# Gathering the 1250-row table from memory and looking up five equal tables in one phase, in a recommendation kernel

### What does this kernel compute?

```python
e = jnp.stack([tbl_0[ids[:, 0]], tbl_1[ids[:, 1]], ..., tbl_25[ids[:, 25]]], axis=1)   # 2048 x 26 x 32
x1 = jnp.einsum('bik,bjk,hij->bhk', e, e, W1) + b1[None, :, None]                      # 128 x 26 x 26
x2 = jnp.einsum('bik,bjk,hij->bhk', x1, e, W2) + b2[None, :, None]                     # 128 x 128 x 26
z = jnp.sum(jnp.concatenate([x1, x2], axis=1), axis=-1)
h = jnp.concatenate([z, dense_ctx], axis=1)
h = jnp.maximum(h @ W_top1 + b_top1, 0.0)
h = jnp.maximum(h @ W_top2 + b_top2, 0.0)
y = h @ W_top3
```

### What was edited?

Table 25 leaves the tables held in SBUF and is gathered by GpSimd like the large ones, so a tile has 21 gathers and five small tables, all of 1000 rows. The ten one-hot instructions and ten matmuls a tile for it go. The lookup of a tile is one phase of 40 matmuls, behind bank 5 of a tile (the eight-chunk phase stood behind bank 2, the ten-chunk phase behind bank 5), and one addition of the parts, ahead of a tile's second half. The eight one-hots of a tile, which all stood in its first half, are divided four and four between the halves.

```diff
-ROWS8, ROWS10 = 1000, 1250
-TABLES8, TABLES10 = (9, 12, 16, 17, 23), (25,)
-N8, N10 = len(TABLES8), len(TABLES10)
-NSMALL = N8 + N10
+SMALL_ROWS = 1000
+SMALL_TABLES = (9, 12, 16, 17, 23)
+NSMALL = len(SMALL_TABLES)
 LARGE = FIELDS - NSMALL
...
-        LOOK8_AFTER, LOOK10_AFTER = 2, 5
+        LOOK_AFTER = 5
-        ONEHOTS = PER8 + PER10
+        ONEHOTS = PER
...
-            def find_eight(i, q, more, buf, a, onehots=later_onehots):
+            def find_row(i, q, more, buf, a, onehots=later_onehots):
 
                 if a == 0 and onehots is later_onehots:
 
-                    wait_for(dve, look_done, through(i, q, 2, 2 * more - 1))
+                    wait_for(dve, look_done, through(i, q, 1, more))
                 nc.vector.tensor_scalar(
-                    onehots[0][:, a].rearrange("p f n -> p (f n)"), ids_half[buf][:, 0:N8 * P],
+                    onehots[:, a].rearrange("p f n -> p (f n)"), ids_half[buf][:, :],
                     row_of[0:SMALL_PARTS, a:a + 1], None, ALU.is_equal).then_inc(onehot_ready, 1)
 
-            def find_ten(i, q, more, buf, a, onehots=later_onehots):
...
             def find_rows(i, q, more, buf, onehots=later_onehots):
 
                 await_ids(i, q, more)
-                for a in range(PER8):
-                    find_eight(i, q, more, buf, a, onehots)
-                for a in range(PER10):
-                    find_ten(i, q, more, buf, a, onehots)
+                for a in range(PER):
+                    find_row(i, q, more, buf, a, onehots)
...
-                if look and not late_look:
-                    add_parts(i, q, 1, (q + 1) % 2, 0)
                 for h in range(2):
                     if look and h == 1:
-                        add_parts(i, q, 1, (q + 1) % 2, int(not late_look))
+                        add_parts(i, q, 1, (q + 1) % 2)
...
-                        if find and d % 2 == 1:
-                            if h == 0:
-                                find_eight(i, q, 2, q % 2, d // 2)
-                            else:
-                                find_ten(i, q, 2, q % 2, d // 2)
+                        if find and d % 4 == 3:
+                            find_row(i, q, 2, q % 2, PER // 2 * h + d // 4)
...
-                        if find and h == 0:
-                            find_eight(i, q, 2, q % 2, NA // 2 + n)
-                        if find and h == 1:
-                            for a in range(TENS_BY[n], TENS_BY[n + 1]):
-                                find_ten(i, q, 2, q % 2, a)
+                        if find and n % 2 == 1:
+                            find_row(i, q, 2, q % 2, PER // 2 * h + NA // 4 + n // 2)
...
-            def look_up(i, q, more, group):
+            def look_up(i, q, more):
...
-                    for a in range(per):
+                    for a in range(PER):
...
-                    if look and n in (LOOK8_AFTER, LOOK10_AFTER):
-                        look_up(i, q, 2, int(n == LOOK10_AFTER))
+                    if look and n == LOOK_AFTER:
+                        look_up(i, q, 2)
```

More of the change, by code:

```diff
@@ L26 @@
 BANKS_PER_BLOCK = TILES_PER_BLOCK * BANKS_PER_TILE
-ROWS8, ROWS10 = 1000, 1250
-TABLES8, TABLES10 = (9, 12, 16, 17, 23), (25,)
-ORDER = tuple(f for f in range(FIELDS) if f not in TABLES8 + TABLES10) + TABLES8 + TABLES10
-N8, N10 = len(TABLES8), len(TABLES10)
-NSMALL = N8 + N10
-LARGE = FIELDS - NSMALL
[L37 to L41, removed]
+SMALL_ROWS = 1000
+SMALL_TABLES = (9, 12, 16, 17, 23)
+ORDER = tuple(f for f in range(FIELDS) if f not in SMALL_TABLES) + SMALL_TABLES
+NSMALL = len(SMALL_TABLES)
+LARGE = FIELDS - NSMALL
+PER = 8
+SMALL_PARTS = SMALL_ROWS // PER
+SMALL_CHUNKS = NSMALL * PER
 SPLITS = 3
@@ L127, in onehots_in @@
         def onehots_in(flat, at):
[L129 to L134, removed]
+            return flat[0:SMALL_PARTS, at:at + SMALL_CHUNKS * P // 2].bitcast(BF16).rearrange(
+                "p (a f n) -> p a f n", a=PER, n=P)
         trip1 = sb("trip1", [P, FIELDS1, BLOCK])
@@ L190, in build @@
         y_now = sb("y_now", [1, BLOCK])
-        row_int = sb("row_int", [P, PER8 + PER10], mybir.dt.int32)
-        row_of = sb("row_of", [P, PER8 + PER10])
+        row_int = sb("row_int", [P, PER], mybir.dt.int32)
+        row_of = sb("row_of", [P, PER])
         acc_first = [ctx.enter_context(nc.psum_tensor(f"acc_first{i}", [P, 512], F32)) for i in range(2)]
@@ L283, in build @@
         PIECES = 4
-        TENS_BY = (4, 6, 8, 9, 10)
-        assert NA // 2 + PIECES == PER8 and TENS_BY[-1] == PER10
+        assert NA // 4 + PIECES // 2 == PER // 2
         HALF_STEPS = G + 1 + NB_ + NA + PIECES
@@ L392, in _ @@
                                     channel_multiplier=1).then_inc(identity_ready, 1)
-            for at, per in ((0, PER8), (PER8, PER10)):
-                nc.gpsimd.iota(row_int[:, at:at + per], pattern=[[1, per]], base=0,
-                               channel_multiplier=per).then_inc(row_int_ready, 1)
+            nc.gpsimd.iota(row_int[:, :], pattern=[[1, PER]], base=0,
+                           channel_multiplier=PER).then_inc(row_int_ready, 1)
             pool.wait_ge(ids_loaded, 16)
@@ L416, in _ @@
                 nc.vector.memset(zero_one[:, n:n + 1], float(n)).then_inc(consts_ready, 1)
-            dve.wait_ge(row_int_ready, 2)
+            dve.wait_ge(row_int_ready, 1)
             nc.vector.tensor_copy(row_of[:, :], row_int[:, :]).then_inc(row_of_ready, 1)
@@ L589, in find_rows @@
             def find_rows(i, q, more, buf, onehots=later_onehots):
                 await_ids(i, q, more)
-                for a in range(PER8):
-                    find_eight(i, q, more, buf, a, onehots)
-                for a in range(PER10):
-                    find_ten(i, q, more, buf, a, onehots)
-            def add_parts(i, q, more, buf, group, acc=acc_look):
-                f, num = ((LARGE, N8), (LARGE + N8, N10))[group]
-                dve.wait_ge(look_done, through(i, q, 2, 2 * more + group + 1))
+                for a in range(PER):
+                    find_row(i, q, more, buf, a, onehots)
@@ L601, in add_parts @@
+            def add_parts(i, q, more, buf, acc=acc_look):
+                dve.wait_ge(look_done, through(i, q, 1, more + 1))
                 nc.vector.tensor_reduce(
-                    rows[buf][:, EMB * f:EMB * (f + num)].rearrange("p (f k) -> p f k", k=EMB),
-                    acc[:, 0:num * SPLITS * EMB].rearrange("p (f s k) -> p f k s", s=SPLITS, k=EMB),
+                    rows[buf][:, EMB * LARGE:EMB * FIELDS].rearrange("p (f k) -> p f k", k=EMB),
+                    acc[:, 0:NSMALL * SPLITS * EMB].rearrange("p (f s k) -> p f k s", s=SPLITS, k=EMB),
@@ L604, in add_parts, with product_tile @@
                     mybir.AxisListType.X, ALU.add).then_inc(look_added, 1)
-            def product_tile(i, q, look=True, find=True, late_look=False):
+            def product_tile(i, q, look=True, find=True):
                 dve.wait_ge(gathered[q], i * (16 * LARGE) + 16 * LARGE)
-                dve.wait_ge(look_added, through(i, q, 2, 2))
+                dve.wait_ge(look_added, through(i, q, 1, 1))
                 wait_for(dve, half_ready, i * (HALVES * HALF_STEPS) + 2 * q * HALF_STEPS)
@@ L654, in product_tile @@
                             ALU.mult).then_inc(half_ready, 1)
-                        if find and h == 0:
-                            find_eight(i, q, 2, q % 2, NA // 2 + n)
-                        if find and h == 1:
-                            for a in range(TENS_BY[n], TENS_BY[n + 1]):
-                                find_ten(i, q, 2, q % 2, a)
-                if look and late_look:
-                    add_parts(i, q, 1, (q + 1) % 2, 1)
+                        if find and n % 2 == 1:
+                            find_row(i, q, 2, q % 2, PER // 2 * h + NA // 4 + n // 2)
             split_dense()
@@ L669, in _ @@
             for k in range(2):
-                for group in range(2):
-                    add_parts(0, k, 0, k, group, (acc_first, acc_second)[group][k])
+                add_parts(0, k, 0, k, acc_first[k])
             set_ones(0)
@@ L681, in _ @@
             find_rows(0, 2, 0, 0)
-            product_tile(0, 1, late_look=True)
+            product_tile(0, 1)
             with dve.Fori(1, LAST_BLOCK) as i:
@@ L697, in take_bank @@
                 return ring[n % len(ring)]
-            def look_up(i, q, more, group):
[L701 to L705, removed]
+            def look_up(i, q, more):
+                pe.wait_ge(onehot_ready, through(i, q, ONEHOTS, (more + 1) * ONEHOTS))
+                wait_for(pe, look_added, through(i, q, 1, more))
+                for f in range(NSMALL):
@@ L706, in look_up @@
                     at = SPLITS * EMB * f
-                    for a in range(per):
+                    for a in range(PER):
                         ins = nc.tensor.matmul(
-                            acc_look[:, at:at + SPLITS * EMB], later_onehots[group][:, a, f, :],
```

(27 more changed lines are left out.)

### What did one profiled run look like?

One profiled execution on the slowest core, in us unless ns is written; L12 is line 12 of the kernel. 1 busy time (PEld: TensorE's weight loads), 2 busy tenths in 40 slices (PEclk: granted clock), 3 DMA queues, 4 the chain that ended last, 5 costly groups with the idle time before them and its releaser, 6 DMA issues.

```text
span 497.7 us, 12855 instructions
## 1 busy us (share of the span) xinstructions
PE 467.3 (94%) x4720; PEld 445.7 (90%) x4720; DVE 374.9 (75%) x1323; ACT 199.3 (40%) x521; POOL 332.5 (67%) x328
## 2 busy tenths in 40 slices
PE   2994888889999999999999999999999999999997
PEld 1553887879999999999999999999999999999995
DVE  5989999689969797886959595968869595849000
ACT  7648523404334252424242433425242424243432
POOL 6878877777777777777777777777777777500000
PEclk9997989999999999999999999999999999999999
DMA  7511020012121202011121111120201112100000
GB/s 262 197 22 44 13 59 15 13 25 51 23 52 18 56 14 58 13 41 32 25 47 23 49 22 50 18 54 12 60 13 31 41 25 47 22 6 12 7 8 0
DMA packets 22043, 19.64 MB, mean 39 GB/s; under 512 B 7080, under 2 KB 18800, under 8 KB 22016
## 3 DMA queue, kind: packets, MB, share of 16 engines
q1 hardware_dynamic: 11776, 14.04, 8.9%
q0 software_dynamic: 10240, 5.26, 7.3%
HBM read 16.23 MB, written 0.01 MB: 33 GB/s over the span
## 4 chain that ended last, share of the span: by engine, by line
PE 87%; DVE 9%; DMA 1%; issue 1%; ACT 1%; SPq 0%; DVEq 0%; ACTq 0%
PE acc_first L783 22%; PE acc_z L809 18%; PE acc_second L792 15%; PE acc_look L708 6%; PE acc_mlp L869 6%; PE acc_z L818 4%; PE acc_mlp L860 4%; PE acc_mlp L861 3%; DVE late L463 3%; PE acc_mlp L875 2%; PE acc_mlp L734 1%; DMA weights<-in_L_rec_W 1%; DVE pairs L634 1%; DVE diag L631 1%; DVE pairs L650 1%; PE acc_z L837 1%
## 5 line engine op out<-in xcount | busy, mean ns | idle before, releaser
L401 POOL DMA_INDIRECT rows<-in_tbl,ids_all x320 | 331.6, 1036 | 99.3 <-issue 97.2
L783 PE MATMUL acc_first<-diag,pairs 128*127 128x108 f32 x1024 | 139.1, 279 | 9.6 <-DVE pairs L650 9.6
L783 PEld LDWEIGHTS acc_first<-diag,pairs 128*127 128x127 f32 x1024 | 124.7, 193 | 13.9 <-DVE pairs L650 8.0
L792 PE MATMUL acc_second<-diag,pairs 128*89 128x92 f32 x1024 | 102.6, 244 | 0.0
L809 PE MATMUL acc_z<-trip,weights 127*128 127x128 f32 x832 | 98.0, 276 | 1.2 <-ACT weights L975 0.8
L1016 ACT COPY trip<-acc_first 127x432 f32<-127x432 f32 x128 | 66.4, 519 | 80.7 <-PE acc_first L783 78.4
L809 PEld LDWEIGHTS acc_z<-trip,weights 127*128 127x128 f32 x832 | 95.3, 192 | 1.5 <-ACT weights L975 1.0
L792 PEld LDWEIGHTS acc_second<-diag,pairs 128*89 128x89 f32 x1024 | 93.7, 159 | 0.0
L631 DVE COPY diag<-raw 32x416 f32<-32x416 f32 x128 | 71.2, 557 | 26.8 <-PE acc_second L792 23.5
L634 DVE TENSOR_TENSOR pairs<-raw 128x288 f32<-128x288 f32 (+8 forms) x288 | 71.3, 321 | 0.0
L650 DVE TENSOR_TENSOR pairs<-raw 128x288 f32<-128x288 f32 x128 | 56.0, 449 | 0.0
(11 more groups left out here) (101 smaller groups left out, 421.4 us busy)
## 6 DMA issues: line engine op xcount, KB each, us to landing
ids_int<-in_ids_small SPq DMA_DIRECT2D x17, 384.0 KB, 3.6
rows<-in_tbl,ids_all POOLq DMA_INDIRECT x320
gram<-trip SPq DMA_DIRECT2D x112, 8.5 KB
trip<-trip SPq DMA_DIRECT2D x90, 18.0 KB
weights<-in_L_rec_W SPq DMA_DIRECT2D x2, 512.0 KB, 10.1
top<-in_W_top SPq DMA_DIRECT2D x2, 512.0 KB, 10.3
pairs<-in_rows_small SPq DMA_DIRECT2D x1, 800.0 KB, 8.3
trip<-trip SPq DMA_DIRECT2D x32, 8.5 KB
```

What stands on the lines that cost most here:

```text
L401: nc.gpsimd.indirect_dma_start(out=rows[t % 2][:, EMB * f:EMB * (f + 1)], out_offset=None, in_=tables[f], in_offset=bass.IndirectOffsetOnA ...
L783: ins = nc.tensor.matmul(acc_first[n % 2][0:FIRST, FIELDS1 * G * x:FIELDS1 * G * (x + 1)], pairs[half % 2][:, t, 0:FIRST], diag[half % 2][ ...
L792: ins = nc.tensor.matmul(acc_second[n % 2][0:SECOND, SECOND_FIELDS * G * x:SECOND_FIELDS * G * (x + 1)], pairs[half % 2][:, t, FIRST:COLS] ...
```

### How fast was the old version?

| of the kernel before | |
|---|---|
| median time of three runs | 499.07 us |
| the profiled execution's own time, its span | 499.86 us, 497.7 us |
| TensorE matmuls busy | 467.3 us, 94% of the span |
| TensorE weight loads busy | 445.7 us, 90% |
| VectorE busy | 374.9 us, 75% |
| GpSimd busy, of it gathers | 332.5 us (67%), 331.6 us in 320 gathers |
| ScalarE busy | 199.3 us, 40% |
| chain of waits that ended last | TensorE 87%, VectorE 9% |

### What did the forecast say?

GpSimd's gathers were to become the pace: last gather's end 432.46 + 18.5 + 2.5 + 2.0 + 7.4 = 462.9 us, 2.0 us after TensorE's old start, so 499.07 + 2.0 = 501.1 us. Predicted: 501.0 us, between 498.0 and 503.6.

### What happened to the run time?

The edit cost 2.3% of the run time.

The changed kernel takes 510.14 us, the median of four runs (508.12 to 514.06), against 499.03 us before: a ratio of 1.0234, 95% interval 1.0172 to 1.0295. The profiled execution took 510.31 us, with a span of 508.5 us. It is slower, well clear of the noise; whether by more than 2% the interval leaves open. Its runs lie further apart (5.9 us) than those of the kernel before (0.4 us).

A forecast was written before the change was run, and what follows sets the result against it.

The forecast's parts named there:

- The bound changes from TensorE to GpSimd: Steady tiles: TensorE drops from 27.02 to about 26.6 us a tile, 21 gathers need 27.4 us and become the pace.
- Sixteen gathers at about 1.25 us, 20 us: GpSimd, whole kernel: sixteen more gathers at about 1.25 us each delay the last gather's end, 432.46 us before, by 20 us.
- I take off 1.5 us for VectorE's lighter work: GpSimd's gathers: less VectorE work was estimated to take 1.5 us off the 20 us that sixteen more gathers add.
- 18.5 us were forecast for the last gather's delay: Last tile: the last gather, ending at 432.46 us before, was to end 18.5 us later.
- Landing, transpose and products of the last tile: Last tile, after its last gather: data land in 2.5 us, transpose takes 2.0 us, first half's products 7.4 us.
- The same work behind it: Last tile: TensorE starts 2.0 us later than 460.88 us, and the work from there to the end is unchanged.
- 2.0 forecast: Whole kernel: last tile's first half ready at 462.9 us instead of TensorE's 460.88 start, so the end comes 2.0 us later.
- The strongest way to the other side: GpSimd's gathers: removed one-hots cause the stretch, gathers take little over 1.25 us, TensorE keeps most of 6 us: 495.5 us.

### Why was the prediction wrong?

The main cause: the gathers became the pace, as forecast, but they also became longer. Their last one ends 26.85 us later than before; 19.9 us of it are sixteen more gathers at 0.94 us and 0.304 us of issue, and 7.1 us are stretch (the time of the gathers above 0.94 us each), because the change thinned out the one-hots between VectorE's products, which read two tensors each. With the one-hots' old density put back, by comparisons whose result nobody reads, the same 21 gathers a tile end 12.2 us earlier and the kernel takes 495.3 us instead of 510.1.

- **The bound changes from TensorE to GpSimd: right.** The prediction read that the gathers were only 0.9 us a tile quicker than TensorE and that a 21st would turn this round. After the change GpSimd and its issue hold 89% of the chain, and TensorE's wait for VectorE's products from 100 us on is 17.0 us, where it was 1.9 us. With the 21st gather left out (and its columns set to zero) the changed kernel takes 490.8 us and TensorE waits 1.5 us, so the other parts of the change save time when the gathers leave room.
- **Sixteen gathers at about 1.25 us, 20 us: right.** The undisturbed gather with its issue is 1.244 us, and leaving sixteen out took 19.3 us off the time.
- **"I take off 1.5 us for VectorE's lighter work": this step failed, and its sign was wrong.** It took the stretched gathers to go with the amount of VectorE's work. In these runs they go with how closely its products are broken up by short instructions with one tensor input. VectorE became 27.6 us less busy and the stretch rose from 30.8 to 37.9 us; without any one-hots between the products it is 42.1 us, with eight in the first half and ten comparisons in the second 25.6 us; with the same ten behind the last product 30.4 us. So 18.5 us were forecast for the last gather's delay and 26.85 us came, 8.35 us too little in the sum.
- **Landing, transpose and products of the last tile: nearly right.** 2.5 us of landing were 1.43, which takes off 1.1 us. The transpose and the products took 9.3 us, where 9.4 were forecast.
- **"The same work behind it" missed 1.6 us.** The last tile took 38.45 us from TensorE's start to the end, where it had taken 36.81. TensorE had stood idle for 2.98 us before it, and the granted clock then stood at 1.2 instead of 2.4 GHz from about 471.7 to 475.1 us. Half of these 3.4 us is 1.7 us of work lost (an estimate), about what was missed.
- The sum: 2.0 forecast + 8.35 - 1.1 + 1.6 = 10.85 us; the span grew by 10.8.
- **The strongest way to the other side was named the wrong way round.** It had the removed one-hots as what stretches the gathers, with 495.5 us. A kernel with 21 gathers a tile does run in 495.3 us, but by putting such instructions back, so that the two times agree is luck.

Which part of the change did what, in medians: with the ten small comparisons added and the eight one-hots in the first half 495.3 us; without the comparisons 503.0 us; with the eight then divided four and four, which is the change, 510.1 us. The same ten comparisons moved behind the last product gave 504.7 us. By the medians, then, losing the ten small one-hots cost some 8 us and the division some 7 us, although the one took work away and the other added none.

The two are not equally sure. In a tile without a long gather the stretch is about 1.1 us in the kernel before, 0.96 with the old density and 21 gathers, 1.31 with the eight one-hots in the first half alone, 1.43 in the changed kernel and 1.54 with none. So the ten small instructions are worth 0.35 us in every such tile, 4.6 us in the thirteen from the third to the fifteenth. The division is worth 0.12 us, 1.6 us in thirteen; the rest of its 7 us stands in the first two tiles and in long gathers, which come in some tiles and not in others, and one of the five runs of the kernel without the division took 512.5 us. What the division costs beyond 1.6 us is therefore not shown.

The clue stood in the profile of before. Timelines of GpSimd and VectorE in that kernel, first while one-hots follow each other, then while the first tile's products do, with no one-hots between:

```profile
10.70 0.95 POOL L401 DMA_INDIRECT rows<-in_tbl,ids_all  x1 [0.31 <-issue]
11.96 0.95 POOL L401 DMA_INDIRECT rows<-in_tbl,ids_all  x1 [0.30 <-issue]
13.21 0.94 POOL L401 DMA_INDIRECT rows<-in_tbl,ids_all  x1 [0.30 <-issue]
...
43.73 3.08 POOL L401 DMA_INDIRECT rows<-in_tbl,ids_all  x1 [0.30 <-issue]
```

```profile
10.00 2.68 DVE L576 TENSOR_SCALAR trip<-ids_half,row_of 125x640 bf16<-125x640 f16 x8 [1.66 <-ACT ids_half L950]
12.60 1.71 DVE L585 TENSOR_SCALAR trip<-ids_half,row_of 125x128 bf16<-125x128 f16 x10
...
42.96 1.26 DVE L640 TENSOR_TENSOR pairs<-raw 128x128 f32<-128x128 f32 x8
44.12 1.56 DVE L650 TENSOR_TENSOR pairs<-raw 128x288 f32<-128x288 f32 x4
```

Eighteen one-hots in a row leave three gathers at 0.94 to 0.95 us, and a gather that begins in an unbroken run of products (40.91 to about 45.7 us, by the chain of waits) takes 3.08 us. So the one-hots are not what stretches the gathers.

In the kernel with no one-hots between the products, a gather that began in an unbroken run of them took 2.77 us and ended 0.82 us behind the run (273.98 to 274.80), so it was held over several products and not over one. Most gathers over such runs in the same kernel took only 1.13 to 1.36 us.

What stays open is which gather is caught. In the changed kernel the nine products that open a half also follow each other without a break, for 2.22 us, and the gathers over them took only 1.00 and 1.04 us. One one-hot does not always let a gather through: the gather of 1.43 us that began at 214.94 us ended 0.33 us after the one-hot behind its four products (216.04 to 216.37). Nor is it settled why, with no one-hots between the products, most halves have two gathers of 1.13 and 1.36 us and others, with the same instructions, one of 2.77 us. And with the old density put back, 21 gathers a tile have 25.6 us of stretch, less than the 30.8 us of twenty before. That the long ones come and go may be why the changed kernel's runs differ by 5.9 us; this is argued, not shown.

### What carries over to other kernels?

When two engines are within a few per cent of each other, cost the change on both, and on the second as a rate with its disturbances, since a slower second engine eats the first one's gain. On this kernel GpSimd's gathers are disturbed where VectorE instructions that read two tensors follow each other with few breaks, so short one-input work belongs between those products, and taking such work away can cost more time than it frees (495.3 us with ten more such instructions a tile, 503.0 without). Before putting a stretch down to "VectorE is busy", look at which instructions stand beside a stretched row and which beside an undisturbed one.

### What did the runs show of the hardware?

- Ten short VectorE comparisons more a tile, between the products of its second half, made a kernel with 21 gathers 7.6 us faster (503.0 to 495.3 us), and the same ten behind the last product did not (504.7 us).
- A short wait of TensorE can cost more than itself. After the 2.98 us of idle time ahead of the last tile, the granted clock of the changed kernel averaged 0.78 and 0.65 in the stretches below (it was at its level of 1.2 GHz for a part of each, and at 2.4 GHz for the rest), and eight matmuls took 1.94 us. After an idle time of 1.03 us, in the kernel with the comparisons behind the products, the clock stayed at 2.4 GHz and the same eight took 1.06 us.

Windows of the kernel after (stretch, length, then busy time of TensorE, its weight loads, VectorE, ScalarE and GpSimd, granted clock as PEclk, DMA share, GB/s), and the timeline of TensorE in the other kernel:

```profile
470.00:473.00 3.00, 2.90 (x22) 2.91 (x23) 2.87 (x8) 0.81 (x2) 0.00 (x0) 0.78 0.01 3
473.00:476.00 3.00, 3.00 (x22) 3.00 (x21) 3.00 (x17) 0.81 (x2) 0.00 (x0) 0.65 0.00 0
```

```profile
462.56 1.14 PE L757 MATMUL acc_first<-diag,pairs 128*127 128x108 f32 x8 [1.03 <-DVE pairs L631]
...
464.16 1.06 PE L757 MATMUL acc_first<-diag,pairs 128*127 128x108 f32 x8
```
